# A fused cross-attention gate and ternary gated MLP: the same instructions in a new order on all five queues

**Profiler page.** How to read it: one execution, slowest core, us unless ns; L and a number is a source line. 1 busy time by engine, 2 the same in 40 slices (tenths; PEclk the granted TensorE clock), 3 DMA queues, 4 the chain that set the end, 5 groups by cost and what they waited for, 6 DMA issues and landing times.

```text
span 158.4 us, 2380 instructions
## 1 busy us (share of the span) xinstructions
PE 138.2 (87%) x711; PEld 75.0 (47%) x711; DVE 119.2 (75%) x179; ACT 104.2 (66%) x172; POOL 106.2 (67%) x158
## 2 busy tenths in 40 slices
PE   1686894789969999996989999899997999999992
PEld 1585793655523544442435445344443444544451
DVE  0158959899899899758999989979466458487732
ACT  3269768999957956935799966569213859546310
POOL 3032762989895896699658889449998407976910
PEclk9999999599999999999999999999999999999999
DMA  4699999991110699990881912521893680188693
GB/s 122 218 411 407 408 423 417 395 376 44 35 34 4 138 209 272 227 231 1 157 129 25 192 66 66 128 100 35 181 256 89 160 115 2 27 154 225 162 284 133
DMA packets 46004, 27.94 MB, mean 176 GB/s; under 512 B 37543, under 2 KB 37928, under 8 KB 45992
## 3 DMA queue, kind: packets, MB, share of 16 engines
q1 hardware_dynamic: 45696, 27.79, 63.5%
q10 hardware_dynamic: 296, 0.01, 0.1%
HBM read 14.55 MB, written 4.20 MB: 118 GB/s over the span
## 4 chain that ended last, share of the span: by engine, by line
PE 30%; POOL 24%; DVE 19%; issue 13%; ACT 8%; DMA 2%; ACTq 1%; POOLq 0%; DVEq 0%
PE ps L1404 11%; PE ps L1441 9%; POOL hq L587 5%; DVE raw L1125 4%; DVE c_all L1034 3%; DVE bn L1003 3%; DVE x_top L1043 3%; ACT junk L720 3%; DVE h_top L1132 3%; POOL rnorm L512 3%; DMA th_ring<-in_L_xattn_b_dram 2%; PE ps L1310 2%; PE ps L1363 2%; ACT w2T L725 2%; POOL ln_r L488 2%
## 5 line engine op out<-in xcount | busy, mean ns | idle before, releaser
L1404 PE MATMUL ps<-w2T,xqT 128*128 128x512 f16 (+1 forms) x192 | 40.7, 362 | 3.1 <-DVE raw L1125 3.1
L1404 PE MATMUL ps<-w1T,xqT 128*128 128x512 f16 (+1 forms) x192 | 40.7, 361 | 2.4 <-ACT raw_room L805 1.8
L1441 PE MATMUL ps<-w3T,hqT 128*128 128x512 f16 x165 | 37.2, 379 | 0.1
L805 ACT ACTIVATE raw_room<-ps,deq 128x1408 f32<-128x1408 f32 x16 | 22.9, 1431 | 20.2 <-PE ps L1404 11.8
L1125 DVE SCALAR_TENSOR_TENSOR raw<-ps,deq,raw_room 128x1408 f32<-128x1408 f32 x16 | 26.9, 1684 | 10.7 <-PE ps L1404 6.7
L1404 PEld LDWEIGHTS ps<-w2T,xqT 128*128 128x128 f16 x192 | 18.2, 98 | 23.7 <-DVE raw L1125 5.3
L1404 PEld LDWEIGHTS ps<-w1T,xqT 128*128 128x128 f16 x192 | 18.4, 98 | 23.2 <-ACT raw_room L805 4.1
L1132 DVE TENSOR_REDUCE h_top<-raw 128x1 f32<-128x1409 f32 x16 | 25.8, 1610 | 0.1
L1441 PEld LDWEIGHTS ps<-w3T,hqT 128*128 128x128 f16 x165 | 16.0, 98 | 18.8 <-issue 0.7
L587 POOL TENSOR_SCALAR hq<-raw,h_scale 128x1408 f16<-128x1408 f32 x15 | 23.0, 1537 | 2.6 <-DVE h_scale L1135 2.4
L816 ACT ACTIVATE junk<-raw 128x1410 f16<-128x1410 f32 x16 | 21.9, 1369 | 1.7 <-DVE raw L1125 1.7
(11 more groups left out here) (106 smaller groups left out, 181.4 us busy)
## 6 DMA issues: line engine op xcount, KB each, us to landing
c_all<-in_x_dram SPq DMA_DIRECT2D x16, 256.0 KB, 10.1
out_dram<-out_ring SPq DMA_DIRECT2D x15, 256.0 KB, 2.7
raw<-in_L_ffn_w_dram SPq DMA_DIRECT2D x4, 704.0 KB, 12.4
raw_room<-in_L_ffn_w_dram SPq DMA_DIRECT2D x3, 768.0 KB, 8.7
raw<-in_L_ffn_w_dram SPq DMA_DIRECT2D x3, 768.0 KB, 11.8
hq<-in_ctx_dram SPq DMA_DIRECT2D x2, 256.0 KB, 6.5
raw_room<-in_L_ffn_w_dram SPq DMA_DIRECT2D x1, 512.0 KB, 10.9
raw<-in_L_ffn_w_dram SPq DMA_DIRECT2D x1, 512.0 KB, 11.3
```

Of the source, the lines that this page charges most:

```text
L805: s.activation(gate[:, t % GATES, :], ps_gate[:, 0:H], ACT.Silu, scale=deq[:, 0, t:t + 1]).then_inc(silu_done, 1)
L1404: last = m.matmul(bank[:, lo:hi], xqT[:, i % XT, k, :], wT[w][:, k, lo:hi], start=(k == 0), stop=(k == KD - 1))
L1441: last = m.matmul(ps_y[t % 2], hqT[:, t % HT, k, :], w3T[:, :, k, :], start=(k == 0), stop=(k == KH - 1))
```

**Timings so far.**

| | before |
|---|---|
| time, median of 3 runs | 159.05 us (158.44 to 159.94) |
| the profiled execution: time, span | 160.19 us, 158.4 us |
| TensorE matmul busy | 138.2 us (87%) |
| VectorE busy | 119.2 us (75%) |
| GpSimd busy | 106.2 us (67%) |
| ScalarE busy | 104.2 us (66%) |
| TensorE busy from 0 to 20, 20 to 40, 40 to 60 us | 12.29, 16.21, 17.97 us |
| TensorE busy from 60 to 80, 80 to 100, 100 to 120 us | 18.44, 19.43, 19.40 us |
| VectorE busy in the same six stretches | 10.01, 17.66, 18.35, 16.64, 19.08, 15.04 us |

**Reference program.**

```python
x = x + tanh(g_xattn) * (0.6 * sigmoid(si[:, :, None] + sj[:, None, :] + b) + 0.4 * layernorm(x))   # si, sj = ctx @ Wi, ctx @ Wj
y = layernorm(x)
def bitlinear(x, w):      # 8-bit activations by row, weights rounded to -1, 0, 1 by their mean |w|
    xn = x * rsqrt(mean(x * x) + 1e-6)
    s = 127 / max(|xn|);  xq = round(xn * s) / s
    t = 1 / mean(|w|);    wq = clip(round(w * t), -1, 1) / t
    return xq @ wq.T
x = x + tanh(g_ffn) * bitlinear(silu(bitlinear(y, w1)) * bitlinear(y, w2), w3)
```

**Patch.** The calls at the ends of the five blocks (sync queue, GpSimd, ScalarE, VectorE, TensorE) are put in another order. No call is added or taken away, none goes to another engine, and no buffer or wait is changed. The diff is cut to the first half of each list, where the text speaks of it, with all of TensorE's.

```diff
--- before.py
+++ after.py
@@ -390,59 +390,59 @@
...
             turn_x(2)
             turn_x(3)
+            load_x(13)
+            load_x(14)
+            turn_w3(0)
             turn_x(4)
-            turn_w3(0)
-            load_x(12)
-            load_x(13)
             turn_x(5)
-            load_x(14)
+            turn_w3(1)
             load_x(15)
+            load_ctx(3)
+            turn_h(0)
             spread_sj(2)
-            turn_h(0)
             turn_x(6)
-            turn_w3(1)
-            load_ctx(3)
+            turn_h(1)
             turn_w3(2)
             turn_w3(3)
-            turn_h(1)
             turn_x(7)
             turn_h(2)
+            turn_h(3)
+            turn_x(8)
             spread_sj(3)
...
@@ -611,6 +611,7 @@
             affine_x(1)
             conv_rows(7)
             step_x(0)
+            dequant_gate(0)
             conv_rows(8)
             slopes_x(2)
...
@@ -619,91 +620,90 @@
             affine_x(2)
             affine_x(3)
             quant_x(1)
-            dequant_gate(0)
+            hidden_floors()
+            dequant_up(0)
             step_x(1)
-            dequant_up(0)
+            ctx_product(2)
             dequant_x(1)
-            ctx_product(2)
-            hidden_floors()
             quant_x(2)
             slopes_x(3)
+            quant_x(3)
             step_x(2)
-            quant_x(3)
             conv_w(2, 0)
+            dequant_x(2)
             conv_w(2, 1)
-            dequant_x(2)
             quant_x(4)
+            conv_w(2, 2)
+            mean_x(0)
             quant_x(5)
             step_x(3)
+            dequant_x(3)
             quant_h(0)
-            dequant_x(3)
-            conv_w(2, 2)
             quant_h(1)
             quant_x(6)
-            quant_x(7)
             conv_w(2, 3)
             dequant_h(0)
+            quant_x(7)
             step_x(4)
+            dequant_x(4)
+            quant_h(2)
+            ctx_product(3)
             slopes_x(4)
-            ctx_product(3)
-            mean_x(0)
             affine_x(8)
...
@@ -843,116 +843,116 @@
             gates()
             sum_w(0, 0)
             score(0)
+            score(1)
+            score(2)
             sum_w(0, 1)
-            score(1)
             sum_w(0, 2)
+            score(3)
             sum_w(0, 3)
-            score(2)
-            square_x(0)
-            score(3)
+            ctx_out(1)
             evac_rows(0)
             evac_rows(4)
-            ctx_out(1)
+            square_x(0)
+            sum_w(1, 0)
+            sum_w(1, 1)
+            evac_x(0)
+            sum_w(1, 2)
+            square_x(1)
+            scores_out(1)
+            sum_w(2, 0)
+            th_neg_x(0)
+            conv_w(1, 1)
             evac_rows(5)
-            sum_w(1, 0)
-            evac_x(0)
-            sum_w(1, 1)
-            sum_w(1, 2)
-            scores_out(1)
-            conv_w(1, 1)
-            sum_w(2, 0)
-            sum_w(2, 1)
+            score(4)
             evac_w(1, 1)
             evac_w(1, 2)
             evac_w(1, 3)
             evac_w(1, 4)
-            square_x(1)
-            score(4)
+            sum_w(2, 1)
             silu(0)
             evac_x(1)
+            square_x(2)
             sum_w(2, 2)
-            square_x(2)
             square_x(3)
             score(5)
             silu(1)
             score(6)
+            score(7)
             affine_x(4)
-            score(7)
             affine_x(5)
-            store_sj(2)
             silu(2)
             affine_x(6)
-            th_neg_x(0)
+            square_h(0)
+            affine_x(7)
+            silu(3)
+            store_sj(2)
             square_x(4)
             square_x(5)
-            affine_x(7)
-            silu(3)
-            square_h(0)
+            square_x(6)
             silu(4)
-            square_x(6)
             square_h(1)
+            square_h(2)
+            silu(5)
+            square_x(7)
+            square_h(3)
+            square_h(4)
+            silu(6)
             score(8)
-            square_x(7)
-            silu(5)
-            square_h(2)
-            th_neg_x(1)
             score(9)
-            square_h(3)
-            silu(6)
-            finish(0)
-            store_sj(3)
-            square_x(8)
-            square_h(4)
             score(10)
             score(11)
+            finish(0)
+            square_h(5)
+            square_x(8)
+            finish(1)
+            store_sj(3)
+            affine_x(10)
+            th_neg_x(1)
+            affine_x(11)
+            square_x(9)
+            square_h(6)
+            th_neg_x(2)
             silu(7)
-            affine_x(10)
-            affine_x(11)
-            square_h(5)
-            square_x(9)
-            square_x(10)
-            finish(1)
...
@@ -1164,108 +1164,108 @@
...
+            stats_x(0)
             spread_out()
             gate_factors()
-            stats_x(0)
             half_scores(0)
             sum_w(0, 0)
             intercept(0)
+            make_x(0)
             sum_w(0, 1)
-            make_x(0)
             sum_w(0, 2)
+            max_x(0)
             stats_x(1)
             scale_w(0)
             evac_rows(1)
-            max_x(0)
+            evac_rows(2)
             intercept(1)
-            evac_rows(2)
             sum_w(1, 0)
+            evac_rows(3)
+            weight_factor(0)
             half_scores(1)
-            evac_rows(3)
-            evac_rows(6)
+            make_x(1)
             clip_w1(0)
-            clip_w1(1)
-            make_x(1)
+            max_x(1)
             stats_x(2)
             scale_w(1)
-            weight_factor(0)
+            conv_w(1, 0)
+            weight_factor(1)
+            conv_w(1, 5)
+            evac_rows(6)
+            evac_w(1, 0)
+            intercept(2)
             evac_rows(7)
-            conv_w(1, 0)
-            intercept(2)
+            sum_w(2, 0)
+            clip_w1(1)
+            stats_x(3)
             evac_rows(8)
-            conv_w(1, 5)
-            evac_w(1, 0)
-            max_x(1)
-            weight_factor(1)
-            sum_w(2, 0)
-            stats_x(3)
             evac_w(1, 5)
             make_x(2)
             stats_x(4)
             max_x(2)
             hidden(0)
-            sum_scores(2)
+            max_h(0)
             intercept(3)
             scale_w(2)
-            max_h(0)
             hidden(1)
+            intercept(4)
+            clip_w3(0)
             make_x(3)
-            intercept(4)
             max_x(3)
             hidden(2)
-            clip_w3(0)
+            sum_scores(2)
+            clip_w3(1)
             make_x(4)
+            hidden(3)
             max_h(1)
-            hidden(3)
             max_x(4)
-            clip_w3(1)
-            stats_x(5)
+            weight_factor(2)
             hidden(4)
             clip_w3(2)
+            clip_w3(3)
+            max_h(2)
+            hidden(5)
+            stats_x(5)
             stats_x(6)
-            weight_factor(2)
-            clip_w3(3)
-            hidden(5)
+            hidden(6)
+            sum_scores(3)
             intercept(5)
-            max_h(2)
-            sum_scores(3)
             max_h(3)
             make_x(5)
+            intercept(6)
             max_x(5)
-            stats_x(7)
-            hidden(6)
-            intercept(6)
             max_h(4)
             make_x(6)
             max_h(5)
+            hidden(7)
+            stats_x(7)
             max_x(6)
-            hidden(7)
-            max_h(6)
             stats_x(8)
             hidden(8)
+            max_h(6)
             intercept(7)
...
@@ -1449,19 +1449,19 @@
             turn_rows(0)
             turn_rows(1)
             turn_rows(2)
+            turn_rows(3)
             sum_w(0, "scores", 1)
-            turn_rows(3)
+            turn_ctx(1)
             turn_rows(4)
+            scores(1, "sums", 1)
+            turn_x(0, "scores", 2)
             turn_rows(5)
-            turn_ctx(1)
-            scores(1, "sums", 1)
-            turn_rows(6)
-            turn_x(0, "scores", 2)
-            turn_rows(7)
-            turn_rows(8)
             spread_scores(1)
             sum_w(1, "x", 1)
+            turn_rows(6)
+            turn_rows(7)
             turn_w(1, 0)
+            turn_rows(8)
             turn_w(1, 1)
             turn_w(1, 2)
             turn_w(1, 3)
@@ -1487,30 +1487,30 @@
             gate_product(7)
             last_product(1)
             last_product(2)
-            gate_product(8)
             up_product(7)
             last_product(3)
+            gate_product(8)
             up_product(8)
-            last_product(4)
             gate_product(9)
             up_product(9)
+            last_product(4)
+            last_product(5)
             gate_product(10)
+            last_product(6)
+            gate_product(11)
             up_product(10)
-            last_product(5)
-            gate_product(11)
-            last_product(6)
```

(180 more changed lines are left out.)

4 lines of the change are left out of this document (removed).

**After the run.** Faster: a run takes 3.0% less time than it did.

| | before | after |
|---|---|---|
| time, median of 4 runs | 159.4 us (158.44 to 159.94) | 154.77 us (153.89 to 157.06) |
| ratio, 95% interval | | 0.970 (0.961 to 0.978) |
| the profiled execution: time, span | 160.19, 158.4 us | 154.29, 152.5 us |
| TensorE busy, 40 to 60, 60 to 80, 80 to 100, 100 to 120 us | 17.97, 18.44, 19.43, 19.40 | 20.00, 18.79, 20.00, 20.00 |
| VectorE busy in the same stretches | 18.35, 16.64, 19.08, 15.04 | 19.62, 18.69, 19.69, 14.56 |

The new order is 3.0% faster: 4.6 us by the medians, where 2.0 were forecast. One of the four runs after, that of 157.06 us, fell into the slower state that some executions show, and the ratio leaves it out. In two later sets of runs, on two chips, it measured 0.969 (0.964 to 0.974) and 0.966 (0.963 to 0.970).

What follows compares the result with a forecast made beforehand. TensorE was taken to set the time from 33.30 us on, so only gaps or an earlier start could be won: 159.05 - 2.5 (gaps) + 0.5 (prologue) + 0 (tail) = 157.05 us, predicted as 157.1, range 154.6 to 160.6 us.

Steps and rivals of the forecast that it cites:

- only waits and an earlier start could be won: TensorE from 33.30 us on: no instruction goes away, so the change can win only gaps or an earlier start.
- I take 2.5 us of the 5.5 as won: VectorE stays nearly full in this stretch: Gate and up products: of 5.5 us of TensorE gaps, 2.5 us close, as VectorE stays nearly full there.
- the late waits: Counted within the 3.1 us of gaps behind VectorE's gated product; the moves named were gated products of tiles 3 to 6.
- the wrong holder of the 1.45 us wait: Gap at 74.03: ended by the evacuation of tile 6, which no longer stands behind scores 8 and 9 on ScalarE.
- Its fear that gains are given back: Middle, VectorE: maxima that are put off return as later quantised tiles, so only 2.5 of 5.5 us is won.
- a first product 0.5 us later: Prologue: the start of the dense stretch moves by 0 to +1 us, counted as +0.5 us.
- w1's scale did come later: Prologue: the scale of w1 comes later because two scores now stand ahead of a weight sum; no size given.
- w2's 0.5 us earlier: Prologue: the scale of w2, at 27.05 before, was forecast to come 0.3 us earlier.
- A wait inside the first product: Its third chunk waits for the last two w1 row blocks, evacuated behind the 1.61 us w3 sum and one statistics pair.
- The forecast of no change in the tail: Behind the dense stretch: the tail holds the same four products and the last tile's chain, so 0 us.

**Why the forecast was right in its direction and too small in its size.**

The main cause: TensorE's waits between products closed almost entirely. TensorE binds, and 5.5 us of waits for VectorE, ScalarE and a transposing DMA (3.1, 1.8 and 0.6 us) stood in the kernel before; 0.9 us for the DMA and 0.3 us without a named releaser stand in it after. The time from the start of the first product to that of the last four fell from 109.7 to 104.5 us in the two profiles, 5.2 us of the 5.9 us by which their spans differ. The kernel went from 159.4 to 154.8 us, ratio 0.970. Two more profiles of the new order gave 104.9 and 106.9 us, so 5.2 us is the better end of 2.9 to 5.2; the kernel before has one profile, and the same with only the new prologue gave 109.6.

1. That only waits and an earlier start could be won was right; the matmul time stayed at 138.2 and 137.5 us.

2. The step that failed was the size of the gain in waits, "I take 2.5 us of the 5.5 as won: VectorE stays nearly full in this stretch". All but 1.2 us of the waits closed, and the time between first and last products fell by 5.2 us. VectorE was not full: between 40 and 100 us it was busy 54.1 of 60 us before and 58.0 after, so 3.9 of the 5.9 us that it had stood idle were used. It had waited for slopes, sums and factors of other engines. In the kernel before, VectorE idled 2.30 us at this line:

```profile
69.23 0.46 DVE L1016 TENSOR_SCALAR icept<-th_sum,t_neg,slope_mean 128x1 f32<-128x1 f32 x2 [2.30 <-POOL slope_mean L492]
```

VectorE was 83 to 95% busy by stretches of 20 us and still gave time back; here the share of busy time did not bound the reordering.

3. The forecast left the late waits out of its reasoning. Two waits of 0.60 and 0.79 us, ahead of the second products of tiles 10 and 12, were in the 3.1 us that it counted, but it spoke only of tiles 3 to 8. Moving two calls of VectorE (a gated product ahead of a maximum, another ahead of a sum that was waiting for GpSimd) closed both and brought 1.5% alone (0.980 to 0.991 of the time before). With everything else in the new order and only the last part of each list put back, the kernel took 0.994 of the time before, so the new end carries some 2.4% on top of the new middle and prologue.

4. It named the wrong holder of the 1.45 us wait. It held that scores 8 and 9 on ScalarE delayed the evacuation of tile 6. The evacuation had been waiting 3.82 us for a 0.20 us factor on GpSimd, which stood behind a 2.36 us product and others. With that factor and one of VectorE's moved, and the scores left, the wait was gone, though the kernel took 0.994 of the time before, since another wait grew from 0.57 to 1.48 us. The profile had the row: ScalarE's evacuation waited 8.3 us in all for that factor.

5. Its fear that gains are given back (maxima put off come back as later quantised tiles) was right for partial changes, not for this one. With the lists cut into prologue, middle and end, the new middle alone measured 0.998 and the new end alone 1.030; both together 0.974. Each alone leaves a wait where it meets the old order: 1.60 us behind an output evacuation, and 5.54 us behind a gate evacuation. Behind the second the granted clock was 0.50 for 5.6 us, which cost another 2.9 us. Seven calls moved on the old order gave 0.994 and twelve 1.022. Middle and end belong together, though not call by call: the new middle with two calls of the end moved gave 0.976.

6. The prologue had the wrong sign: a first product 0.5 us later was forecast. The new prologue alone measured 0.995 (0.990 to 1.000), and the new order without it 0.974 against 0.969 on the same chip, some 0.8 us each way, both at the edge of the measurement. w1's scale did come later (16.1 to 18.3 us in the first profiles) and w2's 0.5 us earlier (27.2 to 26.7), as forecast, though each moves by over 1 us between profiles of kernels with the same prologue. Why the later first scale didn't matter is argued, not shown: TensorE's list has w2's transposes ahead of the first product as well. A wait inside the first product, forecast because the last row blocks of w1 come later, is there in some profiles with the new prologue, 0.3 to 0.6 us. The forecast of no change in the tail held: from the last four products to the end it was 15.4 and 15.2 us.

What stays open: which calls of the new middle, beyond the factors on GpSimd, are needed. The new middle with the two late moves gave 0.976, no small set of middle moves came near it, and the sets tried don't separate them. Nor do the profiles, one of each kernel, account for every time: kernels with a stretch of 108.5 us measured 0.985 and 0.994.

**What to carry to other kernels.**

Size a reordering by the sum of waits of the engine that binds, and follow each wait through the queues of all engines to its last releaser: here a 0.2 us instruction behind a 2.4 us one held ScalarE for 3.8 us and TensorE for 1.45. Expect nearly all of that sum only from a plan that orders the lists together; a part of it, or a few moves by hand, opened as much as it closed in most of the runs here. Look for small factors that other engines wait for, and for long instructions of the feeding engines that sit ahead of the one that frees a PSUM bank.

**What the runs showed of the hardware.**

VectorE's sum with two SBUF inputs (128x1024, fp32) takes 1.27 us where it begins first. Where a GpSimd product that reads SBUF had begun 0.23 us earlier, it took 3.22 us and ended 1.08 us behind that product's end at 36.38, as if it had done nearly all its work only then. It ended 1.08 us behind GpSimd's end in two more cases: 2.97 us, behind the same product, in the kernel with the new prologue and middle, and 2.38 us, behind a conversion of w3 that ended at 46.01, in the kernel with only the new middle, where TensorE then waited 0.92 us. The other way round GpSimd lost: a 0.19 us instruction that began at 34.88, 0.14 us behind the sum, took 1.18 us and ended 0.05 us behind it. The Trainium skill says in "SBUF — State Buffer", section "Who interferes with whom", that a VectorE instruction with two SBUF inputs contends with a GpSimd instruction that reads SBUF and that the order of issue decides which of the two is blocked; the trace agrees. It is a race between two queues, won or lost by when each gets there, so one order showed stretches of 104.5, 104.9 and 106.9 us in three profiles, the last with the lost race and a wait of 1.83 us. The median of its times didn't show it.

The first product began between 31.4 and 34.3 us in twelve profiles that share the old prologue, so that the profiles of one execution each can't size a prologue change of 0.5 us.

Between 40 and 120 us the granted clock was 1.00 in all four stretches, before and after, so the clock has no part in the gain there. Ahead of the first product it differed: from 20 to 30 us it was 0.90 before and 1.00 after, but 0.50 in the second profile of the new order, whose first product came at 31.63, ahead of the 32.77 of the first; so the clock doesn't explain the earlier start either. It did fall behind the longest waits of TensorE: after 5.54 us without work in the kernel with only the new end, it was 0.50 from 85.4 to 91 us, and twelve instructions took 4.88 us instead of 2.54.
